# Post-norm attention block on eight cores: the last three head pairs in halves of 256 queries

### What does this kernel compute?

```python
q, k = layernorm(q), layernorm(k)              # per head
scores = einsum("bhqd,bhkd->bhqk", q, k) / sqrt(D)
masked = (col > row) | (row - col >= 512)
attn = softmax(where(masked, -inf, scores))
out = einsum("bhqk,bhkd->bhqd", attn, v) @ W_out + b_out
x1 = layernorm(x + out)
x_q = activation_quant(simple_rms_norm(x1))    # rounded to 8 bits per row
y = layernorm(x1 + x_q @ (w_int8 * weight_scale).T + bias)
```

### Which lines change?

Steps 29 to 31 are replaced by six half steps of 256 queries: (29, first half), (29, second), (30, first), (31, first), (30, second), (31, second). A half has three units: two of 2 x 256 columns for each head, and one of 2 x 128; the first needs no mask. Values and denominators of a half share one bank (`ov[j % 2]`), so that two halves alternate between two banks. The first halves hold tiles 12 and 13, so tile 12 is projected between the last scores, ahead of the last products, and tile 13 behind them; tiles 12 and 13 use the two `d` banks, 14 and 15 the score banks. On VectorE the first eviction of tile 9 moves up behind the output of pair 28, and the eviction and statistics of tile 12 come ahead of the last two halves' outputs; on ScalarE the root for tile 12 stands ahead of the last half's reciprocal. The transpose of tile 11 is queued behind the store of tile 8 and the load of tile 12.

```diff
+HALVES = ((29, 0), (29, 1), (30, 0), (31, 0), (30, 1), (31, 1))
+def half_units(h):
+    i = 2 * h
+    return [[(i + 2, 0, i, 2), (i + 3, 256, i, 2)],
+            [(i + 1, 0, i, 2), (i + 4, 256, i, 2)],
+            [(i, 0, i, 1), (i + 5, 128, i + 1, 1)]]
...
+def half_base(j):
+    return base(LATE) + 3 * j
...
-        d0 = ps("d0", [128, 512], F32)
-        d1 = ps("d1", [128, 512], F32)
+        d = ps("d", [128, 1024], F32)
+        d1, d0 = d[:, 0:512], d[:, 512:1024]
...
+        def proj_bank(t):
+            return [d, d, sc[0], sc[1]][t - TAIL]
+        def ffn_tail_bank(t):
+            return [d, sc[0], sc[1], d][t - TAIL]
...
-                        for i in range(t - 4, t):
+                        for i in range(t - 4, t if t < TAIL else t - 1):
...
+                if t == TAIL:          # after the load of tile 12
+                    i = TAIL - 1
+                    e.wait_ge(s_q8, i + 1)
+                    e.wait_ge(s_ffn, 2 * (i - 1))
+                    e.dma_start_transpose(
+                        out=q8T[i % 2].rearrange("p (k n) -> p k n", n=128),
+                        in_=q8[i % 2]).then_inc(s_tr[i % 2], 16)
...
+            def pv_half(k):
+                j, u = divmod(k - base(LATE), 3)
+                p, h = HALVES[j]
+                c = p % 8
+                if u == 0:
+                    e.wait_ge(s_at, LATE + max(j - 1, 0))
+                    e.wait_ge(s_exp, k + 1)
+                else:
+                    e.wait_ge(s_pm, base(LATE) + 2 * j + u)
+                for n, (r, col, q0, nq) in enumerate(half_units(h)[u]):
+                    slot = (4 * (NG - 1) - 4 + r) % 8
+                    first, last = u == 0 and n == 0, u == 2 and n == 1
+                    to = (q0 - 2 * h) * 128
+                    for b in range(2):
+                        for i in range(2):
+                            w = ones if b else vt[:, slot, c * 128 + 64 * i:c * 128 + 64 * i + 64]
+                            m = e.matmul(ov[j % 2][64 * i:64 * i + 64,
+                                                   256 * b + to:256 * b + to + nq * 128], w,
+                                         pT[k % 4][:, i * 512 + col:i * 512 + col + nq * 128],
+                                         start=first and b == 0, stop=last and b == 1,
+                                         skip_group_check=True)
+                m.then_inc(s_pv, 1)
...
+            k0 = base(LATE)            # TensorE's order
+            scores_half(k0)
+            pv(LATE - 1, 3)
+            scores_half(k0 + 1)
+            pv(LATE - 1, 4)
+            scores_half(k0 + 2)
+            ffn(9, 0)
+            pv_half(k0)
+            scores_half(k0 + 3)
+            pv_half(k0 + 1)
+            scores_half(k0 + 4)
+            guard(NP - 1)
+            ffn(9, 1)
+            pv_half(k0 + 2)
+            scores_half(k0 + 5)
+            pv_half(k0 + 3)
+            scores_half(k0 + 6)
             e.wait_ge(s_cr, NP)
             shift(NP - 1)
...
+            pv_half(k0 + 14)
+            take("d1")
+            e.wait_ge(s_at, LATE + 4)
+            proj_half(TAIL, 0)
+            scores_half(k0 + 17)
+            pv_half(k0 + 15)
+            take("d0")
+            proj_half(TAIL, 1)
+            pv_half(k0 + 16)
+            pv_half(k0 + 17)
...
+            e.wait_ge(s_h, 2 * TAIL + 2)
+            proj_half(TAIL + 1, 0)
+            proj_half(TAIL + 1, 1)
+            e.wait_ge(s_exp, half_base(6))
+            e.wait_ge(s_at, LATE + 6)
+            proj_half(TAIL + 2, 0)
...
+            normalise(NP - 1)          # VectorE's order
+            attn_out(LATE - 1)
+            y_evict(9, 0)
+            abs_max(11)
+            quant_scales(11)
+            guard_max(NP - 1)
+            quantise(11)
+            y_evict(9, 1)
+            attn_half(0)
+            shift_queries(NP - 1)
+            second_norm(8)
...
+            attn_half(3)
+            second_norm(10)
             h_tail(TAIL)
             statistics(TAIL, s_mv)
+            attn_half(4)
             shift2_tail(TAIL - 1)
             first_norm(TAIL)
+            attn_half(5)
             h_tail(TAIL + 1)
...
+            denominators_half(4)       # ScalarE's order
+            exp_half(k0 + 17)
             rstd2(TAIL - 1)
-            denominators(NP - 1)
             rstd1(TAIL)
+            denominators_half(5)
```

More of the change, by code:

```diff
@@ L585, in tensor_program, with scores_half @@
                 project(s, 1)
[L587 to L593, removed]
-            guard(NP - 1)
[L595 to L599, removed]
+            def scores_half(k):
+                j, u = divmod(k - base(LATE), 3)
+                p, h = HALVES[j]
+                c = p % 8
+                if u == 0:
+                    e.wait_ge(s_qp, p + 1)
+                b = (k - base(LATE)) % 2
+                take("sc%d" % b)
+                for r, col, q0, nq in half_units(h)[u]:
+                    slot = (4 * (NG - 1) - 4 + r) % 8
+                    for i in range(2):
+                        m = e.matmul(sc[b][:, i * 512 + col:i * 512 + col + nq * 128],
+                                     kT[64 * i:64 * i + 64, c, slot * 128:(slot + 1) * 128],
+                                     qa[1][64 * i:64 * i + 64, c, q0 * 128:(q0 + nq) * 128],
+                                     start=True, stop=True)
+                m.then_inc(s_S, 1)
+                free["sc%d" % b] = (s_exp, k + 1)
@@ new lines, in proj_half @@
+            def proj_half(t, hf):
+                bank = half(proj_bank(t), hf)
+                for k in range(8):
+                    m = e.matmul(bank, qa[1][:, k, (t % 4) * 128:(t % 4 + 1) * 128],
+                                 half(wo[:, k], hf), start=(k == 0), stop=(k == 7))
+                m.then_inc(s_proj, 1)
+            k0 = base(LATE)
[4 more added lines that the diff above has]
+            scores_half(k0 + 2)
@@ L618, in proj_part @@
[L618 to L630, removed]
+            pv_half(k0 + 4)
@@ new lines, in tensor_program @@
+            scores_half(k0 + 7)
+            ffn(10, 0)
+            pv_half(k0 + 5)
+            scores_half(k0 + 8)
+            ffn(10, 1)
+            pv_half(k0 + 6)
+            scores_half(k0 + 9)
+            pv_half(k0 + 7)
+            scores_half(k0 + 10)
+            ffn(11, 0)
+            pv_half(k0 + 8)
+            scores_half(k0 + 11)
+            pv_half(k0 + 9)
+            scores_half(k0 + 12)
+            ffn(11, 1)
+            pv_half(k0 + 10)
+            scores_half(k0 + 13)
@@ L632, in ffn_tail @@
+            pv_half(k0 + 11)
+            scores_half(k0 + 14)
+            pv_half(k0 + 12)
+            scores_half(k0 + 15)
+            pv_half(k0 + 13)
+            scores_half(k0 + 16)
+            pv_half(k0 + 14)
[8 more added lines that the diff above has]
+            pv_half(k0 + 17)
             def ffn_tail(t):
@@ L648, in transposes_tail @@
                 m.then_inc(s_q8T, 1)
[L650 to L663, removed]
+            e.wait_ge(s_h, 2 * TAIL + 2)
[4 more added lines that the diff above has]
+            proj_half(TAIL + 2, 0)
+            proj_half(TAIL + 2, 1)
+            proj_half(TAIL + 3, 0)
+            proj_half(TAIL + 3, 1)
             transposes_tail(TAIL)
@@ L770, in attn_out, with attn_half @@
                 e.tensor_mul(qa[g % 2][:, c, :], ov[0], rec).then_inc(s_at, 1)
+            def attn_half(j):
+                p, h = HALVES[j]
+                e.wait_ge(s_rec, LATE + j + 1)
+                e.tensor_mul(qa[1][:, p % 8, 256 * h:256 * h + 256], ov[j % 2][:, 0:256],
+                             rec[:, 256 * (j % 2):256 * (j % 2) + 256]).then_inc(s_at, 1)
             def h_evict(t, hf):
@@ L881, in tile_evict @@
                     y_evict(tf, hf)
-            for s in range(NP):
+            for s in range(LATE):
                 m1, m2 = chunk(s - 1), chunk(s - 2)
@@ L912, in vector_program @@
                     continue
-                if s < LATE:
+                if s >= 8:
                     if s == 8:
@@ L935, in vector_program @@
                     continue
[L937 to L959, removed]
             def statistics(t, ready):
@@ L970, in h_tail @@
                 x = xh[t % 4]
[L971 to L977, removed]
+                e.wait_ge(s_proj, 2 * t + 2)
+                e.tensor_add(x, proj_bank(t), x).then_inc(s_h, 2)
                 e.wait_ge(s_h, 2 * t + 2)
@@ L1002, in shift2_tail @@
                                 scalar2=-1.0, op0=ALU.mult, op1=ALU.mult).then_inc(s_mr2, 1)
-            attn_out(NP - 1)
+            normalise(NP - 1)
[9 more added lines that the diff above has]
+            second_norm(8)
+            y_evict(10, 0)
+            attn_half(1)
+            y_evict(10, 1)
+            second_norm(9)
+            attn_half(2)
+            y_evict(11, 0)
+            y_evict(11, 1)
+            attn_half(3)
+            second_norm(10)
             h_tail(TAIL)
             statistics(TAIL, s_mv)
```

(148 more changed lines are left out.)

42 lines of the change are left out of this document (10 added, 32 removed).

### What does the profiler show before the change?

How to read it: one execution, slowest core, us unless ns; L and a number is a source line. 1 busy time by engine, 2 the same in 40 slices (tenths; PEclk the granted TensorE clock), 3 DMA queues, 4 the chain that set the end, 5 groups by cost and what they waited for, 6 DMA issues and landing times.

```text
span 512.9 us, 10653 instructions; the slowest of 8 cores (509.7 to 512.9 us)
## 1 busy us (share of the span) xinstructions
PE 452.9 (88%) x2994; PEld 201.4 (39%) x2994; DVE 366.2 (71%) x612; ACT 366.3 (71%) x503; POOL 348.8 (68%) x415
## 2 busy tenths in 40 slices
PE   0589788988999999999999999999999987989672
PEld 0233333434444444444444444444444433434231
DVE  3597677565566778866776788866677778755975
ACT  1566777766768888867778888866788887654563
POOL 0255897665777778877777777878777777655340
PEclk9989999999999999999999999999999999889798
DMA  8997698094000000632220000022220100332104
GB/s 227 309 267 226 126 234 154 12 156 81 1 2 1 22 15 8 104 104 84 83 84 1 22 22 23 7 97 84 83 83 1 23 22 22 103 127 80 42 0 165
DMA packets 20792, 42.42 MB, mean 83 GB/s; under 512 B 13568, under 2 KB 13824, under 8 KB 18688
## 3 DMA queue, kind: packets, MB, share of 16 engines
q1 hardware_dynamic: 19584, 32.82, 20.0%
q0 software_dynamic: 1152, 8.91, 10.7%
HBM read 39.11 MB, written 8.39 MB: 93 GB/s over the span
## 4 chain that ended last, share of the span: by engine, by line
PE 73%; issue 7%; DVE 7%; POOL 5%; ACT 4%; DMA 3%; SPq 1%; DVEq 0%; ACTq 0%; POOLq 0%
PE d L360 19%; PE ov L482 13%; PE d L426 9%; PE d L414 9%; PE d L438 8%; PE sc L455 7%; DMA wf_s<-wqk 3%; PE sc L637 3%; PE sc L383 2%; POOL bd L1328 2%; POOL sqk L1290 2%; PE d L391 2%; PE d L399 1%; DVE stats L964 1%; POOL pT L1302 1%
## 5 line engine op out<-in xcount | busy, mean ns | idle before, releaser
L1302 POOL TENSOR_TENSOR pT<-pT,cb_s 128x256 bf16<-128x256 bf16 x176 | 145.4, 843 | 70.2 <-ACT pT L1085 70.1
L1085 ACT ACTIVATE pT<-sc 128x1024 bf16<-128x1024 f32 x136 | 133.2, 1020 | 34.1 <-PE sc L455 21.2
L360 PE MATMUL d<-xT,wqk_s 128*128 128x512 bf16 x464 | 105.5, 379 | 5.9 <-DVE bo_s L911 3.2
L1328 POOL TENSOR_SCALAR bd<-kT,hv 128x63 bf16<-128x63 bf16 (+1 forms) x128 | 62.7, 502 | 39.2 <-DVE kT L722 39.2
L482 PE MATMUL ov<-pT,vt 128*64 128x512 bf16 (+1 forms) x448 | 67.3, 313 | 2.8 <-POOL pT L1302 2.2
L360 PEld LDWEIGHTS d<-xT,wqk_s 128*128 128x128 bf16 x464 | 43.1, 97 | 60.6 <-issue 12.9
L482 PE MATMUL ov<-pT,ones 128*64 128x512 bf16 (+1 forms) x448 | 60.8, 304 | 0.0
L414 PE MATMUL d<-wv_s,xT 128*128 128x512 bf16 x224 | 53.2, 380 | 0.0
L1074 ACT ACTIVATE lnv<-sc,hv 128x1024 f32<-128x1024 f32 x30 | 33.4, 1113 | 24.0 <-PE sc L383 23.4
L455 PE MATMUL sc<-qa,kT 64*128 64x512 bf16 (+1 forms) x448 | 47.4, 304 | 1.6 <-ACT pT L1085 1.5
L438 PE MATMUL d<-wf_s,q8T 128*128 128x512 bf16 x192 | 47.3, 390 | 0.1
(11 more groups left out here) (116 smaller groups left out, 737.8 us busy)
## 6 DMA issues: line engine op xcount, KB each, us to landing
xh<-x SPq DMA_DIRECT2D x16, 512.0 KB, 3.4
out<-xh SPq DMA_DIRECT2D x16, 512.0 KB, 2.7
xh<-wqk SPq DMA_DIRECT2D x4, 1024.0 KB, 10.9
wf_s<-wqk SPq DMA_DIRECT2D x4, 1024.0 KB, 14.1
xT<-xT POOLq DMA_DIRECT2D x3, 1024.0 KB, 10.7
wo_s<-xT SPq DMA_DIRECT2D x2, 1024.0 KB, 11.7
wo_s<-wv SPq DMA_DIRECT2D x4, 512.0 KB, 12.6
wo_s<-wo POOLq DMA_DIRECT2D x1, 2048.0 KB, 22.4
```

What stands on the lines that cost most here:

```text
L360: m = e.matmul(z_bank(n, i), wqk[:, c, k, i * 128:(i + 1) * 128], xT[g % 2][:, k, :], start=(k == 0), stop=(k == 7))
L1085: e.activation(out=pT[k % 4], in_=sc[sc_index(p, u)], func=AF.Exp).then_inc(s_exp, 1)
L1302: return e.tensor_mul(both(t, c0, c1), both(t, c0, c1), mb)
L1328: m = e.tensor_scalar(out=dst[:, i0:i1, :], in0=src[:, at[i0]:at[i0] + i1 - i0, 0:NKEY], scalar1=gkh[h], scalar2=kaph[h], op0=ALU.mult, op ...
```

### How fast was the old version?

| what | value |
|---|---|
| time, median of 3 runs | 514.68 us (514.61 to 515.62) |
| profiled execution: its own time | 514.48 us |
| its span (first to last instruction, slowest core) | 512.9 us |
| TensorE matmul busy | 452.9 us (88%) |
| VectorE busy | 366.2 us (71%) |
| ScalarE busy | 366.3 us (71%) |
| GpSimd busy | 348.8 us (68%) |
| granted TensorE clock, core 3 | 0.972 |

### What was predicted before the run?

TensorE was taken as nearly always busy from the guard product to the last pair's output, then VectorE's tail-tile order as the pace; +3.0, -1.3, -1.35, -4.7, +2.6 and -0.6 sum to -2.35 us: 512.3, between 508.8 and 515.9.

### Did it help?

The kernel now needs 1.1% more time.

The changed kernel takes 520.41 us (median; 520.39 to 521.6) against 514.68 us for the kernel before: a ratio of 1.0112, interval 1.0094 to 1.013, so it is slower by 1.1%. Some executions of a kernel fall into a slow state (one of four of the kernel before here, at 523.81 us), and times are compared between fast executions alone. The forecast was 512.3 us, with 508.8 to 515.9 as its range.

The account below looks back on a forecast made before the run.

Parts of the forecast that it names:

- The late transpose: Tile 11's transpose reaching TensorE late: no term in the sum, named only among the waits on the slower side.
- its unlikely case: TensorE waits, lower clock stays, last reciprocal stands behind tile 12's root: 1.35 and 2.5 us lost, about 516.5; slower, chance 0.22.
- The lower clock was to go: Half an FFN on TensorE: 3.25 us at the lower clock becomes 1.90 with denser work, -1.35 us.
- Narrower products, +3.0 us: TensorE's last three pairs: narrower units and a sixth scores unit cost about +1.0 us a pair, +3.0 in all.
- Products ahead of the guard's wait, -1.3 us: TensorE before the guard product: two products of 0.64 us now stand ahead of its wait, -1.3 us.
- Tile 13's eviction at once behind the last output (-4.7): VectorE's tail: tile 12's eviction, statistics and root come before the last output, tile 13's eviction directly after: -4.7 us.
- the wait for tile 12's root (+2.6): Last reciprocal waits for tile 12's root, 3.9 us behind its projection, with only 1.3 covered by products: +2.6 us.
- Tile 12's FFN was to take 0.6 us less: Tile 12's FFN on TensorE took 5.70 us, 1.9 above two halves at 1.90; a third counted, -0.6 us.

### Why was the prediction wrong?

The main cause: TensorE waits 3.4 to 5.5 us on each of the eight cores for the transposed tile 11, and its clock falls behind that wait. On the slowest core the wait was 5.48 us in the trace; eight FFN matmuls behind it took 3.57 us on four cores, where they take 1.90 at the upper clock; the granted clock of that stretch was 0.71 on the slowest core, and 1.00 with the wait removed. With the transpose alone put ahead of the store and load again, the kernel took 514.72 us, not 520.41. With the new queue order kept and only tile 8's second normalisation, which releases that store, moved about 5 us up, it took 514.46 us. Two ways to remove the same wait give the same time, that of the kernel before (514.8 us beside these two).

The change put three links in a row: tile 8's normalisation moved from 436.36 to 443.98 us, its store took 4.0 us, and the transpose was issued behind the load of tile 12 and took 5.5 us to land (4.3 to 5.5 on the eight cores). With no load ahead, it landed in 2.7 to 2.8 us on every core of the kernel before. The Trainium skill, "DMA: Bandwidth & Descriptors", section "Queues, rings and completion order", says that each DMA engine consumes the descriptors of a queue in the order of its ring; the trace agrees, with 5.5 us behind a load of 512 KB (6.1 in the kernel with tile 8's normalisation moved up) against 2.8 without.

The stretch from VectorE's second eviction of tile 8 (the mark) to its last normalisation, in three parts, each from the profiled execution's slowest core, in us. The parts end with the start of tile 12's eviction, the end of tile 12's quantisation, and the start of the last normalisation. The last two rows have the transpose first as well; "exponentials earlier" means that two score units' exponentials stand ahead of tile 11's quantisation on ScalarE, and "output earlier" that pair 28's output stands ahead of part of a normalisation on VectorE:

| kernel | to tile 12's eviction | to its quantisation's end | to the last normalisation |
|---|---|---|---|
| before | 466.80 - 429.56 = 37.24 | 13.67 | 28.68 |
| changed | 472.97 - 429.93 = 43.04 | 13.71 | 29.55 |
| transpose first | 465.09 - 429.68 = 35.41 | 15.47 | 28.17 |
| exponentials earlier | 464.20 - 429.56 = 34.64 | 15.57 | 29.02 |
| output and exponentials earlier | 464.76 - 431.45 = 33.31 | 13.70 | 29.34 |

Point by point:

- **The late transpose.** The prediction took TensorE to be nearly always busy up to the last pair's output, and gave the late transpose no term in its sum. It named it only among others in its unlikely case, at 516.5 us, in which 2.5 us beside the 1.35 for the clock were to cover all the waits; the chance of being slower was 0.22. This is the step that failed: TensorE stood for that transpose alone 3.4 to 5.5 us. The queue's order was in the diff: store, wait for its landing, load, transpose. The move of tile 8's normalisation behind the shift, in VectorE's order, was in the diff as well; the two were never put together into a time at which the transpose could land.
- **The lower clock was to go** (-1.35 us). It came back, behind the new wait. The sum had counted the 3.25 us of half an FFN before as 1.90; behind the wait it took up to 3.57. With the transpose first the granted clock of that stretch is 1.00, so this step failed by the same cause.
- **Narrower products, +3.0 us.** Oversized. The cost of three pairs in narrower products was put at 1.0 us each. A unit of 2 x 256 columns takes 0.56 us at the upper clock, not 0.64: the one row that the estimate took was of a unit behind a wait, where it takes 0.63 in the changed kernel too, set against a row of 512 columns without one. A unit of 2 x 128 takes 0.34 us, and 0.41 behind a wait, not 0.45. For a pair that is about 4 x 0.56 + 2 x 0.36 = 3.0 us, not 3.5, where 2.7 were counted for the kernel before.
- **Products ahead of the guard's wait, -1.3 us.** Two products that now stand ahead of the guard product were to fill its wait. Not gained as the change stands. These products wait for the output of pair 28, whose bank they write; it stood behind a normalisation on VectorE until 435.25 us, and the guard came at 437.40, where before it was 435.59. With that output earlier (and the transpose first) the guard came at 435.37 us, but TensorE then waited 2.7 us for an exponential that stood behind tile 11's quantisation on ScalarE, and the kernel took 516.98 us. With those exponentials ahead of the quantisation as well the time was 512.90 us, below the 514.6 of before (ratio 0.9964, interval 0.9951 to 0.9976). That gain is not the one predicted. With the exponentials earlier alone the guard is as late as in the changed kernel, yet tile 12's eviction came 33.14 us behind the mark on four cores and 34.5 to 34.6 on the other four, and with the output earlier too it is 33.30 on all eight; with neither it was 35.4 on seven. So the order on ScalarE brought tile 12's eviction forward, and the prediction had no term for it; with the earlier output as well the clock between 433 and 441 us was 1.00 on all eight cores, where without it it had fallen on four. With the exponentials earlier alone the kernel took 513.83 us, which the interval (0.9974 to 1.0018) does not tell from either side.
- **Tile 13's eviction at once behind the last output (-4.7), less the wait for tile 12's root (+2.6).** Tile 13's eviction was to follow the last output, and that output to wait for tile 12's root. It does follow at once, 0.04 us behind. But that output is not what sets it: tile 13's projection ended 0.1 us earlier, and it has to wait for tile 12's eviction out of the same bank. With the last reciprocal ahead of the root, and the transpose first, tile 13 still came 5.09 us behind tile 12, as without, and the kernel took 515.83 us. In the kernel before it was 4.09 on every core. The pair of terms priced the wrong wait.
- **The tail.** From tile 12's eviction to the end of its quantisation 13.67 us became 13.71. That this is nearly the same is in part chance. The quantisation starts 13.02 us behind tile 12's eviction, where before it was 12.34 on every core, so the later tile 13 costs about 0.7 us; but it then took 0.69 us on seven cores, where before it took 1.06 to 1.96. So the terms for tiles 12 and 13 did not bring the gain that was counted. Tile 12's FFN was to take 0.6 us less: on the slowest core it took 5.99 us against 5.70, in part at the lower clock, and 3.6 to 6.4 on the eight cores against 5.5 to 6.5. With the transpose first it took 4.7 to 5.3 on all eight, so there it fell by about what was counted, but the kernel's time did not.

With the transpose first, tile 12's eviction came 1.8 us earlier against the mark than before on the slowest cores of the two executions, and the next stretch took as much back. Over all cores the gain is smaller: 35.4 us on seven cores and 37.1 on one, where before it was 35.6 to 37.3, with a median of 36.1. On the slowest core VectorE's quantisation of tile 12 ran beside GpSimd's addition to tile 15, which had begun before it, and took 2.45 us:

```profile
478.11 2.45 DVE L1031 TENSOR_SCALAR q<-lnv 128x1024 bf16<-128x1024 f32 x1
```

```profile
477.89 2.12 POOL L1425 TENSOR_TENSOR xh<-xh,bo_s 128x1024 f32<-128x1024 f32 x1 [7.99 <-DMA xh<-x]
```

The Trainium skill, "SBUF — State Buffer", section "Who interferes with whom", says that a VectorE operation in a two-port mode, which this kind can enter, and a GpSimd operation each hold a shared pair of ports for a whole instruction, and that the later one is fully blocked. The trace agrees: the quantisation ends at 480.56, 0.55 us behind GpSimd's end at 480.01. On core 0 of the same execution the quantisation began first; there it took 0.69 us, and the addition 2.50 instead of 2.12:

```profile
477.26 0.69 DVE L1031 TENSOR_SCALAR q<-lnv 128x1024 bf16<-128x1024 f32 x1
```

```profile
477.44 2.50 POOL L1425 TENSOR_TENSOR xh<-xh,bo_s 128x1024 f32<-128x1024 f32 x1 [8.14 <-DMA xh<-x]
```

The quantisation took 0.69 us on all the other cores too, so this is the loss of one core, the slowest. That it alone keeps the time of that kernel at the level of before was not tested.

### What carries over to other kernels?

When a diff reorders a DMA queue, write down for each transfer behind the moved one the time of what releases the head, the landing that is waited for, and the landing itself, and set the sum against the time at which the consumer comes; here that was 445.3 + 4.0 + 5.5, plus the issues, against 450.4. When an operation is moved up to fill a wait, look at what it waits for itself, and then at the next engine's order: moving the awaited output up alone cost time here, and the work behind it came earlier only with the new order on ScalarE. A price per product read from a row behind a wait is not that of a product in an unbroken run. A term for a start "at once behind X" needs X to be the last of all the waits; a second wait that ends 0.1 us earlier can take the whole gain away.

### What did the runs show of the hardware?

- A transpose of a tile from SBUF took 2.7 to 2.8 us to land with no load ahead of it, and 4.3 to 5.5 us (4.4 to 6.1 with tile 8's normalisation moved up) on the eight cores when issued 0.49 us behind a load of 512 KB on the same queue.
- TensorE's clock was at the lower of its two levels behind the wait of 5.48 us (granted clock 0.50 from 455 to 460 us; 0.43 us from one matmul of 512 columns to the next, and 3.57 us for eight on four cores, against 1.90), and products ran slower behind the wait of 2.7 us as well (0.72 and 1.06 us a unit, against 0.56). Behind a wait of 2.17 us the clock fell on four cores of one execution (0.59 to 0.98 in stretches of 4 us) and stayed at 1.00 on the other four.
- In an unbroken run at the upper clock, eight products of 512 columns (two units) took 0.98 us, eight of 256 0.56 and eight of 128 0.34: each halving of the columns saved less than half of the time. Behind a wait the last two took 0.63 and 0.41.
- A quantisation of a tile on VectorE took 0.69 us where it began before an addition on GpSimd, and 2.45 where that addition had begun 0.22 us earlier; the addition took 2.50 us in the first case and 2.12 in the second.
